# Decoder layer on eight cores: B and C rounding moved, first decay broadcast split, query rotation folded, fillers behind attention tile 0, feed-forward steps reordered

## The edit

Start: ScalarE rounds the dt columns of the B/C/dt weights, then makes `xh`, and only then rounds the B and C columns and the first convolution weights; `dt_par` has a semaphore of its own. The broadcast of the decays for pairs 0 and 1 is split by pair, and no longer waits for the `sta` loads. Attention: VectorE multiplies by the layer norm's `rl` inside the three rotation instructions (a doubled cosine table is made once in the mixer), so the scaled table `trig_q` is gone; GpSimd's `keys(n)` each come one place earlier; TensorE gets 3 filler products behind the input transposes and 1 and 4 behind groups 2 and 3 of attention tile 0. Feed-forward: new order of `down`, `x2_to_channels`, `divide` and the final norm.

```diff
+ATTEND_WARM = (0, 0, 1, 4)
+X_WARM = 3
-LATE = 3
-X2_AT = 4
+LATE_FROM = 9
+X2_AT = 3
...
             load_sta(slice(0, BATCH), "sta_in")
-            sp.wait_ge(s["sta_in"], 16 * 4)
             sp.wait_ge(s["ec_out"], 32)
-            load_eb(0)
+            load_eb_of_pair(0, "eb_first")
             load_wx(X_RAW + 2)
+            load_eb_of_pair(1, "eb_in0")
...
             last.then_inc(s["x_tr"], 1)
+            keep_clock(bank[5], X_WARM)
             pe.wait_ge(s["aux_lo"], 1)
...
             for g in range(GROUPS4):
                 attend(0, g)
+                keep_clock(bank[4 + g % 2], ATTEND_WARM[g])
...
             attn_out(n)
-            for i in range(LATE, STEPS):
+            down(0)
+            for i in range(3, STEPS):
                 gate_up(i)
                 if i == X2_AT:
                     x2_to_channels(1)
-                down(i - LATE)
-            for i in range(STEPS - LATE, STEPS):
+                if i < LATE_FROM:
+                    down(i - 2)
+                elif i > LATE_FROM:
+                    down(i - 3)
+            for i in range(STEPS - 3, STEPS):
                 down(i)
...
-            act.wait_ge(s["aux_in"], 16 * 2)
+            act.wait_ge(s["aux_in"], 16)
             act.activation(aux_hi[:, :, C_DT:C_DT + DT_ROWS], aux_raw[:, :, 2 * N:AUX], ACT.Copy).then_inc(s["aux_hi"], 1)
-            act.activation(aux_hi[:, :, 0:2 * N], aux_raw[:, :, 0:2 * N], ACT.Copy).then_inc(s["aux_hi"], 1)
-            round_wx(0)
             act.wait_ge(s["x_tr"], 1)
...
                 act.activation(xh[:, kt], bank[kt], ACT.Copy, scale=norm_c[:, kt:kt + 1]).then_inc(s["x_hi"], 1)
+            act.activation(aux_hi[:, :, 0:2 * N], aux_raw[:, :, 0:2 * N], ACT.Copy).then_inc(s["aux_hi"], 1)
+            round_wx(0)
+            act.wait_ge(s["dtp_in"], 16)
...
-            def rope(src, t, rt, ru, done_t, done_u, by):
+            def rope(src, t):
                 qk = src.rearrange("p (h a b) -> p h a b", a=4, b=2)
-                dve.tensor_tensor(rt[:, t], qk, spread(spread(by[:, 0, t], 2, 2), 1, X_HEADS), ALU.mult
-                                  ).then_inc(s[done_t], 1)
+                flat = src.rearrange("p (h c) -> p h c", h=X_HEADS)
+                dve.scalar_tensor_tensor(qrt[:, t].rearrange("p h a b -> p h (a b)"), flat, rl[:, t:t + 1], spread(cos2[:, t], 1, X_HEADS),
+                                         ALU.mult, ALU.mult).then_inc(s["rope_t"], 1)
...
-            dve.wait_ge(s["pow"], 4)
-            dve.tensor_scalar(trig_q[:, :, 0], trig[:, :, 0], rl[:, 0:1], None, ALU.mult).then_inc(s["trig_q"], 1)
...
             add_input(TILES - 2)
+            divide(TILES - 1)
             norm(TILES - 2)
             for i in range(STEPS):
                 hidden(i)
-                if i == 0:
-                    divide(TILES - 1)
                 if i == 1:
                     add_input(TILES - 1)
+                if i == STEPS - 2:
+                    final_statistics()
+                if i == STEPS - 1:
+                    final_norm(0)
                 rest_hid(i)
...
                 if k == PAIRS - 1:
                     keys(0)
+                    keys(1)
```

More of the change, by code:

```diff
@@ L116, in program @@
         names = (
-            "norm_in par_in x_in0 x_in1 x_in2 x_in3 id_in aux_in mask_in eye_in ctx_in tab_in wx_in0 wx_in1 wx_in2 wx_in3 zr_in0 zr_in1 zr_in2 "
+            "norm_in par_in x_in0 x_in1 x_in2 x_in3 id_in aux_in dtp_in eb_first mask_in eye_in ctx_in tab_in wx_in0 wx_in1 wx_in2 wx_in3 zr_in0 zr_in1 zr_in2 "
             "wo_in0 wo_in1 wo_in2 wo_in3 rows_out ec_out sta_in sta_in2 mov_in0 mov_in1 eb_in0 eb_in1 xw_in fw_in "
@@ L122, in program @@
             "ce y sq ssq gate p_init p_xt xt p_sum two_x r1 ln ln_var x1 x1_tr x1_sb p_q rope_t rope_u rope q_tr "
-            "q_sb xb v2 kbd p_s mx sub ex p_pt pt p_av rec at p_at at_sb p_xo xr xln xvar raw_in wqc trig_q "
+            "q_sb xb v2 kbd p_s mx sub ex p_pt pt p_av rec at p_at at_sb p_xo xr xln xvar raw_in wqc "
             "reset_in pos_in xpow x2 x2_tr x2_hi x2_lo w_hi w_lo wd wd_hi wd_lo p_gu sg hid hid_hi hid_lo p_dn fr "
@@ L146, in program @@
         trig = sb("trig", [P, 3, TILES, 4])
-        trig_q = sb("trig_q", [P, 3, TILES, 4])
+        cos2 = sb("cos2", [P, TILES, 8])
         heads4 = sb("heads4", [P, 4, S])
@@ L341, in load_eb, with load_eb_of_pair @@
                                  ).then_inc(s[f"eb_in{j % 2}"], 16)
+            def load_eb_of_pair(k, done):
+                for h in range(2):
+                    lo = h * PAIRS + k
+                    sp.dma_start(eb[h * HP:(h + 1) * HP, 0, k], d["ec_rows"][lo:lo + 1].partition_broadcast(HP)
+                                 ).then_inc(s[done], 16)
             x_tiles = d["x"].rearrange("p (t d) -> p t d", d=D)
@@ L743, in down @@
                     pe.wait_ge(s["pt"], GROUPS4 * TILES)
-                if i == STEPS - 1:
-                    for t in range(2):
+                x = i % H_RING
+                for t in range(2):
+                    if i == STEPS - 1:
                         pe.matmul(down_banks[1][t][:, 0:D], ident[:], x2[:, 2 + t], start=False, stop=False,
                                   skip_group_check=True)
-                pe.wait_ge(s["hid_lo"], i + 1)
-                x = i % H_RING
-                for t in range(2):
+                    if t == 0:
+                        pe.wait_ge(s["hid_lo"], i + 1)
                     ts = slice(t * P, (t + 1) * P)
@@ L933, in _ @@
             act.dma_start(aux_raw[:], d["aux_w"]).then_inc(s["aux_in"], 16)
-            act.dma_start(dtp[:], d["dt_par"]).then_inc(s["aux_in"], 16)
+            act.dma_start(dtp[:], d["dt_par"]).then_inc(s["dtp_in"], 16)
             act.preload_act_table_set(LN_EXP)
@@ L1213, in _ @@
             dve.tensor_copy(dmv[:].rearrange("r i h c -> r i (h c)"), spread(raw_less[:], 1, BATCH)).then_inc(s["mask"], 1)
-            def rope(src, t, rt, ru, done_t, done_u, by):
+            def rope(src, t):
                 qk = src.rearrange("p (h a b) -> p h a b", a=4, b=2)
-                dve.tensor_tensor(rt[:, t], qk, spread(spread(by[:, 0, t], 2, 2), 1, X_HEADS), ALU.mult
-                                  ).then_inc(s[done_t], 1)
+                flat = src.rearrange("p (h c) -> p h c", h=X_HEADS)
+                dve.scalar_tensor_tensor(qrt[:, t].rearrange("p h a b -> p h (a b)"), flat, rl[:, t:t + 1], spread(cos2[:, t], 1, X_HEADS),
+                                         ALU.mult, ALU.mult).then_inc(s["rope_t"], 1)
                 for half, sign in ((0, 2), (1, 1)):
-                    dve.tensor_tensor(ru[:, t, :, :, half], qk[:, :, :, 1 - half], spread(by[:, sign, t], 1, X_HEADS),
-                                      ALU.mult).then_inc(s[done_u], 1)
+                    dve.scalar_tensor_tensor(qru[:, t, :, :, half], qk[:, :, :, 1 - half], rl[:, t:t + 1],
+                                             spread(trig[:, sign, t], 1, X_HEADS), ALU.mult, ALU.mult
+                                             ).then_inc(s["rope_u"], 1)
             def key_rope(t):
@@ L1269, in _ @@
                 dve.wait_ge(s["p_init"], k + 1)
-                dve.wait_ge(s[f"eb_in{k // 2 % 2}"], 32 * (k // 4 + 1))
+                if k == 0:
+                    dve.wait_ge(s["eb_first"], 32)
+                else:
+                    dve.wait_ge(s[f"eb_in{k // 2 % 2}"], 32 * (k // 4 + 1))
                 if k >= 1:
@@ L1301, in _ @@
                     dve.tensor_scalar(trig[:, 2], trig[:, 1], -1.0, None, ALU.mult).then_inc(s["trig_d"], 1)
-                    dve.wait_ge(s["trig_d"], TRIG + 1)
+                    dve.tensor_copy(cos2[:].rearrange("p t (a b) -> p (t a) b", b=2),
+                                    spread(trig[:, 0].rearrange("p t a -> p (t a)"), 2, 2)).then_inc(s["trig_d"], 1)
+                    dve.wait_ge(s["trig_d"], TRIG + 2)
                 if KEY_AT <= k < KEY_AT + TILES:
@@ L1344, in _ @@
             residual(2)
-            dve.wait_ge(s["pow"], 4)
-            dve.tensor_scalar(trig_q[:, :, 0], trig[:, :, 0], rl[:, 0:1], None, ALU.mult).then_inc(s["trig_q"], 1)
             def query_rope(t):
-                dve.wait_ge(s["trig_q"], 2 if t else 1)
+                dve.wait_ge(s["pow"], 5 if t else 4)
                 dve.wait_ge(s["p_q"], t + 1)
-                rope(bank[4 + t][:, 0:D], t, qrt, qru, "rope_t", "rope_u", trig_q)
+                rope(bank[4 + t][:, 0:D], t)
             query_rope(0)
@@ L1380, in less_maxima @@
                     if g == 1 and n == 0:
-                        dve.wait_ge(s["pow"], 5)
-                        dve.tensor_tensor(trig_q[:, :, rest], trig[:, :, rest], spread(spread(rl[:, rest], 2, 4), 1, 3), ALU.mult
-                                          ).then_inc(s["trig_q"], 1)
                         query_rope(1)
@@ L1459, in final_statistics, with final_norm @@
                 variance(r1[:, 0:2], st6[:, 0:2], mv[:, 0:2], rl[:, 0:2], 2, "fln", 0, "xvar")
```

(11 more changed lines are left out.)

## What the kernel has to compute

```python
# per core: x (8 sequences x 64 tokens x 256), all in float32
# 1. state-space mixer, 48 heads of 64 channels, state 128
xn = x * rsqrt(mean(x*x) + eps) * norm_w
z, xc, B, C, dt = split(xn @ in_proj_w.T)            # 3072, 3072, 128, 128, 48
xc = silu(conv_b + causal_conv4(xc)); dt = softplus(dt + dt_bias); A = -exp(A_log)
h  = exp(A*dt)*h + B (outer) xc;  y = h.C + D*xc       # scan over the 64 tokens
x  = layernorm(x + x + (rms(y)*silu(z)) @ out_proj_w.T)
# 2. cross attention, 32 heads of 8, keys and values from ctx (64 per sequence)
q, k = rope(x @ Wq), rope(ctx @ Wk); v = ctx @ Wv
x  = layernorm(x + x + softmax(q.k / sqrt(8)) . v @ Wout + bout)
# 3. gated feed-forward, 704 hidden, int32 weights less 128 times a scale
x  = layernorm(x + x + (silu(x @ Wg) * (x @ Wu)) @ Wd)
```

## Where the time went without the edit

| | before |
|---|---|
| median time of 3 runs (lowest to highest) | 266.81 us (266.09 to 267.73) |
| time of the profiled execution | 266.25 us |
| its span, slowest core (core 2) | 264.5 us, mean granted clock 0.984 |
| span and clock of core 4 | 264.1 us, 0.986 |
| span and clock of core 7, the shortest | 260.4 us, 0.998 |
| TensorE busy in the span | 249.9 us (95%) |
| VectorE, ScalarE, GpSimd busy | 207.9, 161.3, 178.0 us |
| TensorE in the chain that ended last | 69% |

### Its profile

The page is one execution under the profiler, slowest core; times in us unless marked ns, Lnnn a source line. Parts: engine busy times, 40 slices in busy tenths (PEclk is TensorE's granted clock), DMA queues, the critical chain, the costliest instruction groups (busy, mean ns, idle before and its releaser), DMA issues.

```text
span 264.5 us, 6171 instructions; the slowest of 8 cores (260.4 to 264.5 us)
## 1 busy us (share of the span) xinstructions
PE 249.9 (95%) x2289; PEld 204.3 (77%) x2289; DVE 207.9 (79%) x359; ACT 161.3 (61%) x320; POOL 178.0 (67%) x181
## 2 busy tenths in 40 slices
PE   8599889999999999999999999999988999998992
PEld 8587568888887788888888878887865787887991
DVE  0489986899889978897898979994699949546474
ACT  4666977645874688558855794443338687734440
POOL 3586991899999856996599959997446873400011
PEclk9999999999999999999999999999999779999998
DMA  6862899765726463425251414100000000000002
GB/s 134 230 179 70 133 169 208 213 146 158 214 79 191 122 169 125 133 76 152 69 156 48 135 48 137 37 2 0 1 2 0 2 2 2 4 0 2 1 0 79
DMA packets 19111, 24.02 MB, mean 91 GB/s; under 512 B 3922, under 2 KB 16182, under 8 KB 19082
## 3 DMA queue, kind: packets, MB, share of 16 engines
q1 hardware_dynamic: 18378, 22.94, 33.3%
q10 hardware_dynamic: 704, 0.69, 1.2%
HBM read 22.80 MB, written 0.82 MB: 89 GB/s over the span
## 4 chain that ended last, share of the span: by engine, by line
PE 69%; DVE 14%; ACT 4%; issue 4%; POOL 3%; DMA 3%; SPq 1%; POOLq 0%; ACTq 0%; DVEq 0%
PE psum L437 33%; PE psum L548 13%; PE psum L527 5%; PE psum L500 3%; PE psum L808 3%; PE psum L793 3%; DMA wx_raw<-wx 3%; DVE acc L1237 3%; PE psum L757 2%; PE psum L780 2%; PE psum L826 2%; POOL edge L1566 1%; DVE raw_d L1263 1%; PE psum L483 1%; DVE y L1279 1%
## 5 line engine op out<-in xcount | busy, mean ns | idle before, releaser
L1237 DVE SCALAR_TENSOR_TENSOR acc<-psum,par,acc 128x504 f32<-128x504 f32 (+2 forms) x72 | 52.8, 733 | 7.5 <-ACT acc L926 4.7
L548 PE MATMUL psum<-wo_raw,yz 128*128 128x256 f32 x192 | 45.6, 379 | 0.0
L548 PEld LDWEIGHTS psum<-wo_raw,yz 128*128 128x128 f32 x192 | 35.7, 189 | 5.0
L437 PE MATMUL psum<-xh,zh 128*128 128x512 f32 x96 | 37.8, 435 | 0.8 <-DVE yz L1287 0.8
L437 PE MATMUL psum<-xh,wx 128*128 128x512 f32 x96 | 35.9, 415 | 0.2 <-DVE acc L1241 0.2
L1534 POOL TENSOR_TENSOR e_sb<-e_sb,gd 128x512 f32<-128x512 f32 x24 | 32.8, 1368 | 1.8
L1510 POOL TENSOR_TENSOR wx<-wx_raw,wx 128x256 fp32r<-128x256 f32 x24 | 18.0, 754 | 22.9 <-ACT wx L904 22.6
L1506 POOL TENSOR_TENSOR rl<-rl,mhalf 128x1 f32<-128x1 f32 (+2 forms) x9 | 5.5, 615 | 41.1 <-DVE rl L1335 41.1
L1526 POOL TENSOR_TENSOR gd<-g_sb,dd 128x512 f32<-128x512 f32 x24 | 32.1, 1338 | 0.5
L1597 POOL TENSOR_TENSOR ssq<-ssq,sq 128x512 f32<-128x512 f32 x22 | 30.5, 1386 | 0.5 <-ACT sq L1004 0.5
L1008 ACT ACTIVATE psum<-psum 128x512 f32<-128x512 f32 x24 | 14.0, 582 | 23.0 <-PE psum L437 23.0
(11 more groups left out here) (199 smaller groups left out, 615.1 us busy)
## 6 DMA issues: line engine op xcount, KB each, us to landing
eb<-ec_rows SPq DMA_DIRECT2D x24, 256.0 KB, 4.2
zr_raw<-zr SPq DMA_DIRECT2D x24, 192.0 KB, 3.6
wx_raw<-wx SPq DMA_DIRECT2D x24, 128.0 KB, 4.7
wo_raw<-wo SPq DMA_DIRECT2D x24, 128.0 KB, 2.5
raw<-f_w SPq DMA_DIRECT2D x4, 352.0 KB, 3.8
raw_d<-f_wd SPq DMA_DIRECT2D x3, 256.0 KB, 3.3
out<-xo SPq DMA_DIRECT2D x4, 128.0 KB, 1.8
aux_raw<-aux_w ACTq DMA_DIRECT2D x1, 320.0 KB, 5.4
```

The lines of the kernel that those rows point to most:

```text
L437: last = pe.matmul(into, lhs, rhs, start=i == 0, stop=i == len(parts) - 1)
L548: last = pe.matmul(b_o[t // 2][:, t % 2 * D:(t % 2 + 1) * D], yz[:, k % 2, t * P:(t + 1) * P], wo_raw[:, k % O_RAW], start=k == 0 and t % ...
L1237: dve.scalar_tensor_tensor(a3[:, :, j:S], x3[:, :, 0:S - j], par[:, k, TAPS - 1 - j:TAPS - j], a3[:, :, j:S], ALU.mult, ALU.add).then_inc( ...
```

## On the chip

Change in run time: -0.98%.

| | before | after |
|---|---|---|
| median time of 10 runs (lowest to highest) | 266.45 us (265.01 to 291.61) | 264.53 us (262.35 to 283.32) |
| ratio, 95% interval | 1 | 0.9902 (0.9873 to 0.9931) |
| time of the profiled execution | 266.25 us | 263.41 us |
| its span on the slowest core | 264.5 us, clock 0.984 | 261.5 us, clock 1.000 |
| shortest span of its cores | 260.4 us, clock 0.998 | 259.4 us, clock 0.996 |

The kernel is faster by 1.0%, about 2.6 us. Runs above 280 us were disturbed ones, which the ratio leaves out; the other seven of the changed kernel have a median of 263.98 us.

A forecast was written before the change was run, and what follows sets the result against it. The prediction took TensorE, busy for 95% of the span, to bound the kernel. Clock, rotation, feed-forward and start, 2.7 + 1.3 + 1.0 + 0.5 = 5.5 us, gave 261.3 us, with a range of 258.8 to 264.3 us.

The forecast's parts named there:

- the new feed-forward order: Feed-forward: early division and `down` ahead remove most of TensorE's waits of 0.46 and 0.96 us; 1.0 us gained.
- a new wait at the early transposes of x2: Feed-forward: TensorE now meets the transposes of x2 early, counted within the 1.0 us gain.
- The clock term: Attention tile 0, core 2: TensorE's slowed clock loses 3.4 us; fillers let the slowest core keep 2.7 us.
- The price of a filler: Attention: one filler costs 2.69 / 15 = 0.18 us, five cost 0.9 us, partly while VectorE sets the pace.
- The rotation term: Query rotation: the scale table took 1.61 and 0.55 us; about 1.3 of the 2.2 us should be gained.
- The start term: Start: `xh` comes earlier, but scans begin behind taps and GpSimd's later edge steps; 0.5 us gained.
- the chain of dt: Start: `xh` no longer behind the first weights' wait and two roundings, worth 1.6 us for this chain.
- The forecast's way to no gain: Clock falls anyway, fillers cost 1.8 us, edge steps 0.5 us, against 1.8 us kept in rotation and feed-forward: 267.3 us.

## Looking back

### Why the prediction had the direction right and the sum too large

The changed kernel took 0.9902 of the time before (0.9873 to 0.9931), 2.6 us less where 5.5 us had been forecast, and in a second job 0.9945. The gains of the clock and of the rotation came out smaller than forecast, that of the feed-forward larger, and the start lost time where a gain was forecast. That the total stayed on the forecast side owes something to the feed-forward having been put too low.

**The main cause of the gain is the new feed-forward order, with 2.3 us; 1.0 us was forecast.** With that order alone on the old kernel the time was 0.9935 of before (0.9899 to 0.9971), 1.7 us less, with the clock falling as before, and the stretch from the first gate product to the last down product fell from 29.0 to 27.1 us on every core. The mechanism of a part was forecast rightly: TensorE no longer waits 0.46 us for `a_tok` (the divided attention output of the last tile) and 0.96 us for `hid` (the hidden activations). With these, its idle time in that stretch fell from 1.6 to 0.3 us; where the other 0.5 us of the 1.85 went was not traced. The forecast had put a new wait at the early transposes of x2. In the timeline after it is 0.21 us, because `down(0)` and `gate_up(3)` now fill the time until VectorE has the norm (pieces under 0.2 us are left out):

```profile
234.86 0.88 PE psum L836 x4
235.76 0.44 DVE xr L1424
236.22 0.44 DVE st L1353
237.13 0.67 POOL rl L1524
237.83 0.42 DVE x L1430
238.30 0.44 PE psum L726 x2
238.74 0.72 PE psum L767 x6
```

These are pieces of the chain that ended last in the changed kernel. TensorE's attention output product at 234.86 us is followed by VectorE and GpSimd until 238.3 us, and then by TensorE to 256.6 us with nothing longer than 0.04 us between. So the chain leaves TensorE once between the two, but TensorE has work meanwhile.

The forecast left out a second gain. From the last down product to the end of the span, where VectorE and GpSimd make the last norm, the time fell from 4.75 to 4.31 us on the mean core (4.34 us with the feed-forward order alone). In the old order the products that add x2 for both tiles of the last half stood ahead of the last down products; in the new one that of the second tile stands behind the first tile's down products, and by the rows the norm of the first tile runs beside it.

**The clock term failed in its size: 2.7 us forecast, 0.9 us measured.** The step that failed was to take the drop of the worst core of one execution (TensorE at 0.50 through 4 us and 0.65 through 4 more, 3.4 us) for what the time loses. A filler is a matmul whose result nobody reads, put in to keep TensorE at work. With the eight fillers alone on the old kernel the time was 0.9966 of before (0.9944 to 0.9988), and the slowest core's span fell from 263.55 to 262.65 us as the median over runs. Over 24 runs of the old kernel, cores with a mean clock under 0.9935 had a span of 262.5 us, those at 0.995 or above 261.2 us. A drop cost 1.3 us on average, not 3.4. Even on that worst core it cost less than its windows say: from first scores to first gate product it took 35.6 us, the cores with the clock up 33.2 us or less, so 2.4 us. Beside it the cores differ for other reasons: from the first y bank product to the end of the mixer they took from 147.8 to 149.5 us in the changed kernel with the clock up. That remains when the clock is held.

The direction was right. Without the fillers 4.2 of 8 cores had a mean clock below 0.9935, with them 0.14 of 8. The Trainium skill, page "TensorE: Matmul & The Clock Gate", section "What's actually happening", says that the chip sets the clock of TensorE by how busy it has been. At the start the trace agrees in part. With GpSimd's edge products moved ahead of its weight rests, the clock of one core read 0.57 right behind a wait of 1.8 us; three of the eight cores had that wait and kept their clock. In the attention of the kernel before, the profile counts TensorE as busy through all 4 us ahead of the fall (with 64 value products of 18 columns, 2.05 us, among it), so there its busy share does not tell why the clock fell. That the fillers end the fall is shown, why they do is not.

**The price of a filler was misread too.** The forecast divided 2.69 us by 15 records of the trace and got 0.18 us, but one filler is two records and takes 0.27 us. It hardly matters: against the changed kernel without fillers, the stretch from the first scores to those of tile 2 is 1.6 us longer (11.4 to 13.0 us), and 1.4 us of it comes back by the first gate product (21.5 to 20.1 us), where VectorE sets the pace. The net cost was 0.24 us on a core whose clock stays up.

**The rotation term was half there: 1.3 us forecast, about 0.7 us measured.** The two scale tables are gone and the rotation of tile 0 starts 1.0 us earlier after the first residual. But from the first residual to the first scores only 0.45 us are saved (6.67 to 6.22 us), as the chain now goes through TensorE's value products (1.74 us), which stand ahead of the query transposes. The freed time of VectorE became a wait of 0.57 us for the query product. Another 0.2 us are saved up to tile 2, by the run without fillers (11.6 to 11.4 us). A copy for the doubled cosine table, 1.27 us for 32 columns, gives 0.2 us back at the start; there it takes the place of a VectorE subtraction that had been stretched to 1.53 us beside the same GpSimd work and now takes 0.56 us.

**The start term had the wrong sign: 0.5 us gained was forecast, about 1.6 us lost is measured** (on the mean core the first products in the y banks, which gather the scan's output, come 1.5 us later than in the kernel before, and 1.7 us later than with ScalarE's old order put back). This is the step that failed most. With ScalarE's old order alone put back the time was 0.9858 of before (0.9835 to 0.9881), better than the changed kernel in both jobs. The taps of pair 0 began at 19.06 us instead of 20.80 and the median core was 258.6 us instead of 260.5. The prediction saw that the edge products start later, but counted the chain of dt (the step sizes of the scan) 1.6 us earlier and kept 0.5 us of it as a gain. The first products of dt start only 0.6 us earlier (10.74 to 10.17 us on the mean core), and the last step that VectorE does on them ends 0.4 us later (17.42 to 17.80 us), as steps on the way are stretched beside GpSimd's rests: the scan takes 1.11 us instead of 0.69 us on core 2. On the other side, the rounding of B and C, now behind `xh` (the rounded input), holds GpSimd up: it takes up the rest of B and C at 11.20 us, where the kernel before did at 9.49 us. Edge products follow the weight rests, taps follow the edges, TensorE follows the taps. VectorE's large copy into `sta` (68x3072) meets GpSimd in either order: in the new one it stretches the three rests to 4.02 us, in the old one the rests take 2.14 us and an edge product is stretched. So by the rows the late start of GpSimd is what is lost. With the edge products moved ahead of the rests, the rests took 2.20 us, the taps came 1.6 us earlier and TensorE waited 1.8 us for a weight rest: no gain, ratio 1.0001.

That a VectorE copy stretches a GpSimd subtraction is told by the Trainium skill, page "SBUF — State Buffer", section "SBUF: two separate sides": the two engines share a port pair, which some instructions of VectorE and those of GpSimd lock for their whole length, so that the other engine has to wait. The trace agrees. The three rests were longer by 1.9 us while a copy of 2.16 us ran, and with the old order the same copy stretched an edge product of 24 columns to 1.99 us, where the shortest take 0.25 to 0.3 us.

The terms as measured, 2.3 + 0.9 + 0.7 - 1.6 us, leave 2.3 us or 0.9%, between the two measured ratios of the changed kernel (2.6 us or 1.0%, and 0.55%). They come from different kernels and jobs, so the sum is no closer than about a microsecond. Why the mixer differs between cores by up to 1.7 us, with the clock up, wasn't tried and stays open. The forecast's way to no gain, in which the clock falls all the same, did not come: the profiled execution of the changed kernel shows no fall on any core until TensorE has ended its products, and over seven runs of eight cores one mean clock lay below 0.9935. That way kept 1.8 us of rotation and feed-forward, where the forecast's own terms have 2.3 us, and gave no reason.

### What to carry to other kernels

Before booking a piece of work as "off the path", list what the same engine does behind it and who waits for that: here a rounding moved back by 1.7 us (8.80 to 10.49 us on the mean core) reached TensorE through GpSimd and VectorE. On many cores, a gain on the worst core of one execution is worth only the distance to the next slowest one over many runs. Independent work put between a product and its long answer from other engines, as `down(0)` here, pays: the stretch became 1.85 us shorter, where the two waits aimed at were 1.4 us. And look at what follows the last product as well: 0.4 us lay there that the forecast had not counted.

### What was not expected of the hardware

- Small VectorE and GpSimd instructions are stretched by the other engine's large ones: a copy of 32 columns took 1.27 us beside GpSimd's work, an edge product of 24 columns 1.99 us beside VectorE's copy.
- TensorE's clock also fell at the start of some executions: core 4 of the kernel before had 0.50 from 12 to 16 us, cores 0 and 6 had shorter falls there, and core 6 of the old kernel with fillers had 0.57, although three fillers stand ahead of it. So in the profiled execution of the kernel before the second slowest core (264.1 us) had lost its clock at the start, and the slowest (264.5 us) in the attention.
- In the attention the clock fell to 0.50 although the profile has TensorE busy for all of the 4 us ahead.
